# Stacked q and k of an attention layer: moved by head over 128 partitions instead of by part over 32, with other spills, waits and row loads

**Trace summary.** How to read it: one execution, slowest core, us unless ns; L and a number is a source line. 1 busy time by engine, 2 the same in 40 slices (tenths; PEclk the granted TensorE clock), 3 DMA queues, 4 the chain that set the end, 5 groups by cost and what they waited for, 6 DMA issues and landing times.

```text
span 515.6 us, 8362 instructions; the slowest of 8 cores (507.8 to 515.6 us)
## 1 busy us (share of the span) xinstructions
PE 454.8 (88%) x2962; PEld 357.2 (69%) x2962; DVE 370.7 (72%) x852; ACT 304.0 (59%) x621; POOL 116.3 (23%) x105
## 2 busy tenths in 40 slices
PE   7758999798979999999889699999798989999990
PEld 6735666474878876889768466656577867889870
DVE  2659778668559665578977987887765974659886
ACT  4148989775264334647475798997445423655462
POOL 1001201002375630100306600000239540001101
PEclk9879999899999999999999999999999999999996
DMA  8899888967400100005378266920600000000002
GB/s 226 239 246 263 198 213 223 287 203 246 171 0 2 44 19 0 1 2 183 124 162 226 61 199 170 219 110 1 224 1 1 1 0 1 1 1 1 0 1 81
DMA packets 31352, 56.12 MB, mean 109 GB/s; under 512 B 2176, under 2 KB 12416, under 8 KB 31232
## 3 DMA queue, kind: packets, MB, share of 16 engines
q1 hardware_dynamic: 31312, 55.60, 39.1%
HBM read 44.06 MB, written 15.73 MB: 116 GB/s over the span
## 4 chain that ended last, share of the span: by engine, by line
PE 65%; DVE 18%; issue 5%; DMA 4%; ACT 4%; POOL 1%; SPq 1%; POOLq 0%; DVEq 0%; ACTq 0%
PE bank L775 11%; PE bank L913 10%; PE bank L752 9%; PE bank L902 7%; PE bank L945 6%; PE bank L731 6%; PE bank L716 3%; PE bank L734 3%; DVE stats L1325 3%; DVE xn L1340 2%; PE bank L833 2%; DVE masked L1512 2%; DMA stk<-qk_parts 2%; PE bank L675 2%; PE bank L797 2%
## 5 line engine op out<-in xcount | busy, mean ns | idle before, releaser
L1512 DVE CUSTOM_DVE_ANT_0 masked<-bank,mask 128x512 f32<-128x512 f32 x128 | 85.6, 686 | 34.4 <-PE bank L902 32.6
L1165 ACT ACTIVATE probs<-masked,nmax 128x512 f32<-128x512 f32 x128 | 91.6, 717 | 28.5 <-DVE nmax L1512 28.4
L913 PE MATMUL bank<-ident,probs 128*128 128x128 f32 x512 | 79.8, 280 | 6.8 <-ACT probs L1165 2.8
L913 PEld LDWEIGHTS bank<-ident,probs 128*128 128x128 f32 x512 | 61.7, 143 | 26.7 <-issue 14.6
L902 PE MATMUL bank<-stk 128*128 128x512 f32 x128 | 62.5, 493 | 12.2 <-DMA stk<-qk_parts 6.0
L1685 POOL TENSOR_SCALAR ve<-mv 128x4 f32<-128x4 f32 x20 | 4.8, 242 | 272.7 <-DVE mv L1328 272.7
L1401 DVE TENSOR_TENSOR hid_lo<-hid_z_cat,hid_hi 128x512 fp32r<-128x512 f32 x48 | 37.9, 793 | 36.2 <-ACT hid_z_cat L1075 28.0
L1157 ACT ACTIVATE pT<-bank 128x512 f32<-128x512 f32 x80 | 46.8, 585 | 10.0 <-PE bank L913 8.7
L902 PEld LDWEIGHTS bank<-stk 128*128 128x128 f32 x128 | 24.8, 195 | 34.5 <-issue 19.9
L945 PE MATMUL bank<-pT,vn 128*32 128x256 f32 x512 | 40.1, 390 | 2.7 <-DVE ag L1552 2.7
L1067 ACT ACTIVATE hid_hi<-hid_z_cat,vectors 128x512 fp32r<-128x512 f32 x32 | 23.1, 723 | 32.7 <-PE bank L775 31.5
(11 more groups left out here) (166 smaller groups left out, 1075.3 us busy)
## 6 DMA issues: line engine op xcount, KB each, us to landing
stk<-qk_parts SPq DMA_DIRECT2D x64, 256.0 KB, 6.7
qk_parts<-pT SPq DMA_DIRECT2D x8, 512.0 KB, 4.3
qk_parts<-adjT_raw SPq DMA_DIRECT2D x8, 512.0 KB, 6.4
adjT_raw<-in_adj_turned SPq DMA_DIRECT2D x4, 1024.0 KB, 10.6
v_lo<-whole_V SPq DMA_DIRECT2D x4, 1024.0 KB, 9.4
probs<-in_adj SPq DMA_DIRECT2D x2, 1024.0 KB, 11.0
pT<-in_adj SPq DMA_DIRECT2D x2, 1024.0 KB, 11.3
res<-in_x SPq DMA_DIRECT2D x4, 512.0 KB, 8.9
```

Of the source, the lines that this page charges most:

```text
L913: last = pe.transpose(bank[:, k * P:(k + 1) * P], PR[:, t % PROBS, k * P:(k + 1) * P], ident[:, :])
L1165: act.activation(PR[:, i % PROBS, :], SM[:, i % MASKED, :], ACT.Exp, scale=-1.0, bias=NMAX[:, i % MASKED:i % MASKED + 1], accum_out=RS[:, ...
L1512: dve.tensor_tensor_reduce(SM[:, i % MASKED, :], banks[4 + i % SCORE_BANKS][:, :], MASK[s][:, b, :], -float(HD) ** -0.5, 3.0e38, ALU.add, ...
```

**Starting point.**

| what | value |
|---|---|
| time before, median of 3 runs | 518.49 us (517.96 to 522.21) |
| the profiled execution, its own time | 517.77 us |
| its span, slowest core (1) | 515.6 us; the others 507.8 to 512.0 us |
| busy: TensorE matmuls / VectorE / ScalarE / GpSimd | 88% / 72% / 59% / 23% of the span |
| granted TensorE clock of core 1, mean | 0.978 |
| DMA | 56.12 MB, mean 109 GB/s |

**Reference program.**

```python
q, k, v = (split_heads(x @ W + b) for W, b in ((Wq, bq), (Wk, bk), (Wv, bv)))   # 8 heads of 32
scores = einsum('bhqd,bhkd->bhqk', q, k) / sqrt(32)
attn = softmax(where(adj[:, None] > 0, scores, -9e15))
x = layernorm(x + einsum('bhqk,bhkd->bhqd', attn, v) @ Wo + bo)
# layer 1: h = (1+eps)*x + adj@x;  x = layernorm(x + relu(h@W1+b1)@W2+b2)
# layer 2: h = eps*x + adj@x; two weights with an RMS norm and silu between; residual, layernorm
# layer 3: softplus(xn@W_self + L@xn@W_neigh) with the normalised Laplacian L; residual, layernorm
```

**Modification.**

- A stack of (slot, group) is four heads in turn. For each head one transfer brings [hi, lo] of q to all 128 partitions, read twice, and two bring hi and lo of k to 64 partitions each, read twice: 12 transfers instead of 8, the same 2 MB. Before, each of eight transfers brought one part of all four heads to 32 partitions.
- The scratch in DRAM is laid out by head, part, row.
- The score matmuls of the first four tiles of a segment each wait for their own head; before, the first tile waited for all eight transfers.
- The high part is spilled as soon as ScalarE has made it, and the low part when VectorE has; 4 spill transfers instead of 2. No stack transfer starts before both of the group's spills (q and k) are done; before, q's four stack transfers waited for q's spill alone. The next spill waits for all the heads' transfers.
- Of the vectors that are broadcast to all partitions only the 256 values of bv are loaded ahead of the first spill; the other 770 come after the second stack.
- In the first turn, slot 1's value projection and its bias additions move from before the stream to its tiles 0 to 2 (as it was in the second turn). VectorE makes the row sums and the mask of slot 0 ahead of slot 1's low parts, and those of slot 1 at tiles 7 and 9 instead of 5 and 8.

```diff
--- before
+++ after
@@ -73,7 +73,7 @@
-DEGREE_AT, MASK_AT = 5, 8
+DEGREE_AT, MASK_AT = 7, 9
@@ -275,6 +275,7 @@
         columns_loaded, rows_loaded = once("columns_loaded"), once("rows_loaded")
+        bv_loaded = once("bv_loaded")
         wo_loaded = once("wo_loaded")
@@ -331,9 +332,10 @@
         gram_kept = signal("gram_kept", range(7))
-        spilled = [signal(f"spilled{w}", [(s, 1) for s in SLOTS], 16, ahead=[(s, 0) for s in SLOTS]) for w in range(2)]
-        stacked = [[signal(f"stacked{s}{w}", [(1, r) for r in range(4)], 16, ahead=[(0, r) for r in range(4)])
-                    for w in range(2)] for s in SLOTS]
+        spilled = [signal(f"spilled{w}", [(s, 1, a) for s in SLOTS for a in range(2)], 16,
+                          ahead=[(s, 0, a) for s in SLOTS for a in range(2)]) for w in range(2)]
+        stacked = [[signal(f"stacked{s}{j}", [(1, r) for r in range(3)], 16, ahead=[(0, r) for r in range(3)])
+                    for j in range(GH)] for s in SLOTS]
         stored = [signal(f"stored{s}", ["out"], 16) for s in SLOTS]
@@ -456,7 +458,7 @@
         work += work_xnT(0) + work_p1(0) + work_qk(0) + work_xnT(1) + work_p1(1)
-        work += work_qk(1) + [(("v at start", s, h), dve_v, (s, h), -s) for s in SLOTS for h in range(2)]
+        work += work_qk(1) + [(("v at start", 0, h), dve_v, (0, h)) for h in range(2)]
         while len(work) % 4:
...
@@ -503,7 +500,7 @@
-        scratch = [[nc.dram_tensor(f"qk_parts{s}{w}", (2, P, N), F32).ap() for w in range(2)] for s in SLOTS]
+        scratch = [[nc.dram_tensor(f"qk_parts{s}{w}", (GH, 2, HD, N), F32).ap() for w in range(2)] for s in SLOTS]
@@ -525,13 +522,14 @@
+                    if not (g == 0 and it == 0):
+                        for j in range(GH):
+                            sp.wait_ge(*stacked[s][j].at(it, (1 - g, 2), g))
                     for w in range(2):
-
-                        if not (g == 0 and it == 0):
-                            sp.wait_ge(*stacked[s][w].at(it, (1 - g, 3), g))
-                        sp.wait_ge(*dve_lo.at(it, (s, g, w)))
-                        sp.dma_start(scratch[s][w].rearrange("a p n -> p a n"),
-                                     STG[g][w].bitcast(F32)).then_inc(*spilled[w].step((s, g)))
+                        for a in range(2):
+                            sp.wait_ge(*(dve_lo if a else act_hi).at(it, (s, g, w)))
+                            sp.dma_start(scratch[s][w][:, a, :, :],
+                                         STG[g][w][:, a, :].bitcast(F32)).then_inc(*spilled[w].step((s, g, a)))
@@ -541,12 +539,16 @@
                     for w in range(2):
-                        sp.wait_ge(*spilled[w].at(it, (s, g)))
-                        for r in range(4):
-                            part = r % 2 if w == 0 else r // 2
-                            sp.dma_start(STK[s][r * HD:(r + 1) * HD, w, :, :].bitcast(F32),
-                                         scratch[s][w][part].rearrange("(j p) n -> p j n", p=HD)
-                                         ).then_inc(*stacked[s][w].step((g, r)))
+                        sp.wait_ge(*spilled[w].at(it, (s, g, 1)))
+                    for j in range(GH):
+
+                        q = scratch[s][0][j].rearrange("(o a) p n -> o (a p) n", o=1).to_broadcast([2, 2 * HD, N])
+                        sp.dma_start(STK[s][:, 0, j, :].bitcast(F32), q).then_inc(*stacked[s][j].step((g, 0)))
+
+                        for a in range(2):
+                            k = scratch[s][1][j, a].rearrange("(o p) n -> o p n", o=1).to_broadcast([2, HD, N])
+                            sp.dma_start(STK[s][2 * HD * a:2 * HD * (a + 1), 1, j, :].bitcast(F32), k
+                                         ).then_inc(*stacked[s][j].step((g, 1 + a)))
@@ -570,12 +572,13 @@
                 sp.dma_start(ADJ[0], adj_v[0]).then_inc(*adj_loaded[0].step("adj"))
-                sp.dma_start(all_rows[:, :], rows_to_all(rows)).then_inc(rows_loaded, 16)
+                sp.dma_start(bv_rows, rows_to_all(rows[0:D])).then_inc(bv_loaded, 16)
                 spill(0, 0, 0)
                 stack(0, 1, 0)
+                sp.dma_start(all_rows[:, D:N_ROWS], rows_to_all(rows[D:N_ROWS])).then_inc(rows_loaded, 16)
                 for s in SLOTS:
@@ -879,9 +882,8 @@
                 first_qk(0, 1)
-                for s in SLOTS:
-                    for half in range(2):
-                        project_v(0, s, s, half)
+                for half in range(2):
+                    project_v(0, 0, 0, half)
@@ -890,9 +892,8 @@
-                            if i % SEG_TILES == 0:
-                                for w in range(2):
-                                    pe.wait_ge(*stacked[s][w].at(it, (g, 3), 1 - g))
+                            if i % SEG_TILES < GH:
+                                pe.wait_ge(*stacked[s][j].at(it, (g, 2), 1 - g))
@@ -901,7 +902,7 @@
                                       STK[s][:, 1, j, :], start=True, stop=True).then_inc(*pe_scores.step(i))
-                        if i < 2 and it > 1:
+                        if i < 2:
                             project_v(it, it, 1, i)
...
@@ -1483,14 +1484,13 @@
                 split_qkv(2)
+                degree_in(0, 0)
+                make_mask(0, 0)
                 for w in range(2):
                     lo_part(0, 1, 0, w)
-                degree_in(0, 0)
-                make_mask(0, 0)
-                dve.wait_ge(rows_loaded, 16)
-                for s in SLOTS:
-                    for half in range(2):
-                        values(s, s, half)
+                dve.wait_ge(bv_loaded, 16)
+                for half in range(2):
+                    values(0, 0, half)
                 for it in range(1, PAIRS + 1):
@@ -1512,7 +1512,7 @@
                                 3.0e38, ALU.add, ALU.min, NMAX[:, i % MASKED:i % MASKED + 1]).then_inc(*dve_max.step(i))
-                        if 0 <= i - 1 < 2 and it > 1:
+                        if 0 <= i - 1 < 2:
                             values(it, 1, i - 1)
```

More of the change, by code:

```diff
@@ L472, in v_key @@
         def v_key(turn, s, half):
-            return ("v in stream" if s and turn > 1 else "v at start", s, half)
+            return ("v in stream" if s else "v at start", s, half)
         def ran(it, key):
[L478 to L481, removed]
             if key[0] in ("v1T", "v1_gram"):
@@ L493, in bank_read @@
                 elif work[n][0] is not None and ran(it - back, work[n][0]):
-                    return work[n][1].at(it, work[n][2], back + sum(work[n][3:]))
+                    return work[n][1].at(it, work[n][2], back)
                 else:
@@ L562, in load_adjT @@
                         for w in range(2):
-                            sp.wait_ge(*spilled[w].at(it, (1, 1)))
+                            sp.wait_ge(*spilled[w].at(it, (1, 1, 1)))
                     sp.dma_start(ADJT_RAW[:, :, :], adjT_v[2 * it - 2 + s]).then_inc(*adjT_loaded.step(s))
@@ L1010, in hi_part @@
                     if s:
-                        act.wait_ge(*spilled[w].at(it, (0, g)))
+                        act.wait_ge(*spilled[w].at(it, (0, g, 1)))
                     act.wait_ge(*pe_qk.at(it, (s, g, w)))
@@ L1155, in _ @@
                             if t < SET_TILES and j >= 2:
-                                act.wait_ge(*spilled[j - 2].at(it, (1, 0), 1))
+                                act.wait_ge(*spilled[j - 2].at(it, (1, 0, 1), 1))
                             act.activation(PT[:, t // SET_TILES % 2, j, :, b % 2 * P:(b % 2 + 1) * P],
@@ L1528, in _ @@
                             if t < SET_TILES and j >= 2:
-                                dve.wait_ge(*spilled[j - 2].at(it, (1, 0), 1))
+                                dve.wait_ge(*spilled[j - 2].at(it, (1, 0, 1), 1))
                             dve.tensor_copy(PT[:, t // SET_TILES % 2, j, :, b % 2 * P:(b % 2 + 1) * P],
```

**Forecast.** It took saturated transfers to bound the first pair's stream, the engines the rest. A start gain of 4 to 5 us and later waits gave 4.4 to 8.5, taken as 6.5 us: 512.0 us, range 507.5 to 516.5.

**Outcome.** New time over old: 1.5903, so slower.

The changed kernel took 824.28 us (median of 4 runs, 823.89 to 824.81) against 519.2 us before in the same comparison: 1.5903 times as long, with a 95% interval of 1.5834 to 1.5971. All eight cores are alike (819.5 to 821.7 us).

What follows compares the result with a forecast made beforehand.

Steps and rivals of the forecast that it cites:

- a head's 512 KB at 240 GB/s are 2.1 us: First stack of the first pair's stream: tile 0 needs 512 KB, 2.1 us, so starts near 23 us instead of 31.25.
- The scenario for a slower kernel: Saturated stretch: more transfers, partly on 64 partitions, cost 4% over 93 us, 4 us; 522 us; slower by over 1%: 0.06.
- The step on the second pair: Second pair's attention stream: no wait for a stack is on the chain, so nothing is expected to change there.
- The gain of 6.5 us: First pair's stream: gain between at least 4.4 and at most 8.5 us, taken as 6.5 and kept to the end.
- The transfers set the pace of the first stream: First pair's attention stream: transfers at 230 to 248 GB/s, DMA engines 87% to 105% busy in stretches up to 98 us.
- Tile 3 near 29 us instead of 34: Start of the first stream: tiles 1 to 3 follow some 2.1 us apart, a head each; start gain 4 to 5 us.
- Two waits of 0.75 and 3.44 us that go away: Later in the first stream, at a segment's start: both waits should go with one head needed instead of four.
- a gain of 4.4 us: Least gain near tile 51, which needs the last head, landing near 95 us; before, it ran near 100.
- The upper bound's sum: Most that the first stream can gain: 5 us at the start plus 3.4 from the later wait, given as 8.5.
- The projection moved into the stream costs about 1 us: First stream: slot 1's value projection and two additions move in, mostly into stalls, costing about 1 us.

**Why the prediction was wrong.**

The prediction was 512.0 us, between 507.5 and 516.5; the kernel took 824.28. It gave slower by over 1% a chance of 6%.

**The main cause: the new transfers run on 2 and on 4 of the 16 DMA engines.** A stack's source got a leading (outermost) dimension of 2 (each row is read twice), and the target of the spill, the store of the parts to DRAM ahead of it, one of 4 (the heads). The rows of the changed kernel show a DMA share of 0.13 and 50 GB/s in a stack, 0.26 and 94 GB/s in a spill, where the kernel before moved 230 to 248 GB/s:

```profile
15.00:26.00 11.00, 7.45 (x36) 6.34 (x36) 5.04 (x5) 0.69 (x1) 0.00 (x0) 0.84 0.26 94
```

With that dimension raised from 2 to 4 in the stack's sources, its share rose to 0.25 and its rate to 93 GB/s, and the kernel took 666.89 us. With 128 and 64 rows in the leading dimension the stack ran at 224 GB/s and the kernel took 550.75 us, and with the spill's leading dimension at 128 as well (from here on the change with all engines), 516.2 us against 517.45 for the kernel before. These three kernels move the same bytes in the same transfers, but read other rows than the scores need. With the right rows, and each repetition a transfer of its own with a leading dimension of 32 or 64, the kernel took 548.52 us, still 276 us less than the changed kernel. So the stacks cost about 273.5 us and the spills about 34.6, together the whole loss within a few microseconds. The Trainium skill states the rule, in DMA: Bandwidth & Descriptors, section "Why a DMA increments its semaphore by 16 and not by 1": the number of engines k is found from each pattern's slowest dimension that is not 1; it "picks the largest k ≤ 16 that divides both of those dim sizes". These runs agree: 2 gave a share of 0.13, which is two sixteenths, 4 gave 0.25 and 0.26, which is four, and 128 with 64 gave 0.85.

**The step that failed: a head's 512 KB at 240 GB/s are 2.1 us.** The rate was read from transfers whose leading dimension was 32 or 128, and carried over to transfers with one of 2. In the changed kernel consecutive heads' tiles start 10.6 us apart (39.90, 50.49, 61.08 us). A DMA's bytes were counted, and its pattern was not. The scenario for a slower kernel did name "fewer bytes a microsecond", but sized it at 4%, for more and narrower transfers. Neither is the cause of the loss: with twelve transfers of the same sizes on the same partitions, and patterns that use all engines, the kernel took as long as the kernel before, so that their number and width can cost a few microseconds at most.

**The step on the second pair failed with it.** It said that nothing happens there, as no wait for a stack was on the chain. On the mean of the eight cores the first stream's end (the first neighbour-sum matmul) came at 289.3 us instead of 122.1, and the second's at 732.6 instead of 422.8: 167 us lost in the first turn and about 142 in the second. A transfer that was hidden does not stay hidden at a fifth of its rate.

**The gain of 6.5 us would not have come either.** With every transfer on all engines the ratio was 0.9981 (0.9949 to 1.0014), which leaves 2.6 us at most. The first tile did start early, at 24.2 us instead of 30.7 on the mean of the cores, but by the end of the first stream 0.6 us were left (121.5 against 122.1). The stream itself took 97.3 us instead of 91.4: TensorE was busy in it for 88.1 us instead of 85.4, as slot 1's value projection now stood inside it, and idle for 9.1 instead of 5.9. Before, that projection ran ahead of the stream, where TensorE then waited for the first stack anyway. Four steps were off:

- *The transfers set the pace of the first stream.* They do at its start, and only in part after it. The windows of the kernel before on core 0, from the first tile to the stream's end, with TensorE's busy time first behind the length and the DMA share and GB/s last:

```profile
31.00:60.00 29.00, 26.87 (x170) 18.57 (x171) 24.65 (x62) 24.19 (x60) 4.72 (x2) 0.88 0.95 253
60.00:90.00 30.00, 29.42 (x234) 18.95 (x233) 24.67 (x68) 27.99 (x68) 2.38 (x1) 1.00 0.96 244
90.00:122.00 32.00, 29.20 (x239) 19.09 (x240) 25.55 (x71) 25.23 (x65) 3.78 (x3) 1.00 0.90 243
```

  The queue was full, but TensorE was busy too, for 85.5 of 91 us, and the profile names no wait for a stack after the first tile. So an earlier transfer had little idle time to take away.

- *Tile 3 near 29 us instead of 34.* The 34 was misread: on core 1 the four first score matmuls took 2.47 us from 31.25, so tile 3 had ended by 33.7. On core 0 the first four score matmuls were done at 31.8 us in the change with all engines and at 33.5 in the kernel before, so the head start of 6 us for one tile was 1.7 us for four. With slot 1's projection put back before the stream the fourth tile waited for its head until 31.07 us: where four tiles need four heads, the fourth head counts.
- *Two waits of 0.75 and 3.44 us that go away.* They were read on core 1, the slowest of that execution. Here are TensorE's waits before score matmuls in the kernel before, from 26 to 126 us, for core 0 and then core 1 ("issue" is a wait for which the profile names nothing; the long one stands at a segment's start):

```profile
PE bank L902 <- DMA stk<-qk_parts: 7.0, 1, 7.0
...
PE bank L902 <- DMA stk<-qk_parts: 6.0, 1, 6.0
PE bank L902 <- issue: 4.2, 2, 3.4
```

  Core 0 has the wait at the start only; its first stream ended at 122.0 us, core 1's at 127.5. Core 5 has 1.5 us, cores 2 and 6 have 0.4, and the others none. The term was real for one core in one execution. By the other cores there was little to win. Whether the slowest core of other executions had such a wait is not on record, but the ratio of 0.9981 leaves no room for a gain of 4.4 us. (The upper bound's sum, 5 + 3.4, is 8.4 and not 8.5.)
- *The projection moved into the stream costs about 1 us.* It took 2.6 us for each of its halves, at a granted clock of 0.50 after TensorE had idled. Yet it costs nothing in the end: with the projection put back before the stream the kernel took 518.1 us, against 518.5 for the kernel before beside it, and the ratio was the same, 0.9979. The fourth tile waited for its head instead, and TensorE waited for stacks for 6.7 us in all on core 0 once the stream had begun.

**What was right.** With one head needed instead of four the first tile does start some 6 us earlier, once the transfers use all engines. And waiting by head is worth something: with one wait for all four heads, and everything else of the change with all engines, the kernel took 520.7 us, by the ratios 3.4 us more than with waits by head, give or take some 2 us, and 2.4 us more than the kernel before (ratio 1.0046, 1.002 to 1.0072). Thus the rest of the change costs about what these waits give. What in it costs that was not isolated. On core 0 the third stack's issues begin at 60.88 us in the change with all engines and at 57.23 before, though the stream started earlier; the 385 KB of rows that moved in ahead of its spill, the sixteen issues of stack and spill where there were ten, and the spills that now wait for all the heads' transfers, are candidates only.

**What to carry to other kernels.**

Read the outermost dimension of both sides of every transfer before its bytes: a broadcast or a group index in front, 2 or 4 long, took this one from about 220 GB/s to 50 and 94. The sign in a profile is a queue that everyone waits for while the DMA share stands at a small multiple of a sixteenth. Where the repetition is split into transfers of their own instead, count their issues on the queue's engine: at about half a microsecond each, the 24 of a stack took 12.6 us and the 16 of a spill 7.4, and that form was 6% slower than the kernel before, most likely for this reason. Before a wait enters a sum, look at it on several cores: the slowest core's wait may be its own. And ask what the engine that waits does with the time: a projection that ran while TensorE waited cost nothing there, and moved into the stream it used up part of the earlier start.

**What the runs showed of the hardware.**

- In the stretches where a transfer ran on few engines, SyncE was stuck at its issues: a stack's two k transfers took 7.66 us to issue instead of about 1.1. A slow transfer thus delays also what stands behind it in program order, as the 1.08 us issue of the second adjacency at 59.84 us, which was issued at 22.57 us before.
- The waits slowed TensorE beyond their length. In the streams its granted clock was 0.5 to 0.8, as it sat idle for up to 17 us between matmuls (mean over the run 0.78 to 0.79 on every core, against 0.97 to 0.98 before), and the same 2,962 matmuls were busy for 495.9 us instead of 454.8. The mean clock rose again as the waits shrank: 0.86 at 666.89 us and 0.95 at 550.75 us.
